# Fourteen columns of a graph attention's row gather move from GpSimd to SyncE, one row per transfer

## The diff under test

In 14 of the steps (15, 23, ..., 119) the last of the 13 columns is not gathered by GpSimd. SyncE reads the 128 row numbers of that column into SBUF, and over the eight steps from the start of that group of eight it loads 16 of them at a time into registers and starts 16 transfers of one row each into a separate buffer `pull`. ScalarE then copies the full column from `pull` into `G`. The buffer `pull` lies in the storage of one that is no longer used, and one of the iteration's lists of semaphores becomes two.

```diff
+EVERY = 8
+PULLED = [k for k in range(R + EVERY - 1, STEPS) if k % EVERY == EVERY - 1]
...
+        spent = sb("spent", [P, (JB * SB + 1) // 2])
+        junk2 = spent[:, :].bitcast(BF16)[:, 0:JB * SB].rearrange("p (j c) -> p j c", j=JB)
...
+        pull = spent[:, 0:2 * ROW].rearrange("p (a c) -> p a c", a=2)
+        nums = lastd[0:1, 0:2, :].bitcast(U32)
...
+        def gathers(steps):
+            return steps * T - sum(k < steps for k in PULLED)
...
+        def pull_numbers(sp, n):
+
+            if n < len(PULLED):
+                c = PULLED[n] * T + T - 1
+                with nc.allow_non_contiguous_dma(reason="a column's indices"):
+                    sp.dma_start(nums[0:1, n % 2, :], srcp.rearrange("(p c) -> c p", c=CW)[c:c + 1, :]).then_inc(s_nums, 16)
+
+        def pull_rows(sp, regs, n, part):
+
+            if part == 0:
+                sp.wait_ge(s_nums, 16 * (n + 1))
+                wait_count(sp, s_pulled, n - 1)
+            for p0 in range(part * P // EVERY, (part + 1) * P // EVERY, len(regs)):
+                sp.load(regs, nums[0:1, n % 2, p0:p0 + len(regs)])
+                for i, reg in enumerate(regs):
+                    sp.dma_start(pull[p0 + i:p0 + i + 1, n % 2, :], haug[bass.ds(sp.snap(reg), 1), :]).then_inc(s_pull[n % 4], 16)
+            if part == 0:
+                pull_numbers(sp, n + 1)
...
         def sync_attend(sp):
+            regs = [sp.alloc_register(f"pull{n}") for n in range(P // EVERY)]
+            pull_numbers(sp, 0)
             for k in range(R, STEPS + R):
...
                              G[:, k % R, :, :]).then_inc(s_st[k % R], 16)
+                if k // EVERY * EVERY + EVERY - 1 in PULLED:
+                    pull_rows(sp, regs, PULLED.index(k // EVERY * EVERY + EVERY - 1), k % EVERY)
...
+            def pulled(k):
+                n = PULLED.index(k)
+                act.wait_ge(s_pull[n % 4], 16 * P * (n // 4 + 1))
+                wait_count(act, s_st[k % R], 16 * (k // R))
+                nc.scalar.activation(G[:, k % R, T - 1, :], pull[:, n % 2, :], ACT.Copy).then_inc(s_pulled, 1)
...
                 weights(k)
+                if k + 1 in PULLED:
+                    pulled(k + 1)
...
-                for t in range(T):
-                    n = k * T + t
+                for t in range(T - (k in PULLED)):
+                    n = gathers(k) + t
...
                 if k == 0:
                     dve.wait_ge(s_fill, H)
+                if k in PULLED:
+                    dve.wait_ge(s_pulled, PULLED.index(k) + 1)
```

More of the change, by code:

```diff
@@ L40 @@
 LATE = STEPS - 5
+EVERY = 8
+PULLED = [k for k in range(R + EVERY - 1, STEPS) if k % EVERY == EVERY - 1]
+assert P % EVERY == 0
 SB = 403
@@ L381, in attention @@
         JB = 3
-        junk2 = sb("junk2", [P, JB, SB], BF16)
+        spent = sb("spent", [P, (JB * SB + 1) // 2])
+        assert 2 * ROW <= (JB * SB + 1) // 2
+        junk2 = spent[:, :].bitcast(BF16)[:, 0:JB * SB].rearrange("p (j c) -> p j c", j=JB)
         sign1 = sb("sign1", [P, NS])
@@ L488, in attention @@
         s_idx = [sem(f"s_idx{n}") for n in range(2)]
+        s_nums = sem("s_nums")
+        s_pull = [sem(f"s_pull{n}") for n in range(4)]
+        s_pulled = sem("s_pulled")
         s_st = [sem(f"s_st{u}") for u in range(R)]
@@ L514, in by_head @@
             return ap.rearrange("p (h l) -> p h l", l=L)
+        def gathers(steps):
+            return steps * T - sum(k < steps for k in PULLED)
         def gathered(eng, k):
             for q in range(FLY):
-                eng.wait_ge(s_g[q], 16 * (((k + 1) * T - q + FLY - 1) // FLY))
+                eng.wait_ge(s_g[q], 16 * ((gathers(k + 1) - q + FLY - 1) // FLY))
         def sync_prepare(sp):
@@ L1154, in scan_ffn @@
         ps_m = psum[:, 6 * 512:6 * 512 + C]
-        s_own = [sem(f"s_own{b}") for b in range(NF)]
+        s_own = [sem(f"s_own{n}") for n in range(2)]
         s_S = [sem(f"s_S{q}") for q in range(FLY)]
@@ L1205, in own_rows @@
                 t0, t1 = FT[b:b + 2]
-                sp.dma_start(own[:, b % 2, 0:t1 - t0, :], haug.rearrange("(p i) c -> p i c", i=NT)[:, t0:t1, :]).then_inc(s_own[b], 16)
+                sp.dma_start(own[:, b % 2, 0:t1 - t0, :], haug.rearrange("(p i) c -> p i c", i=NT)[:, t0:t1, :]).then_inc(s_own[b % 2], 16)
             def send(q):
@@ L1277, in own_tile @@
                 if i == 0:
-                    pool.wait_ge(s_own[b], 16)
+                    pool.wait_ge(s_own[b % 2], 16 * (b // 2 + 1))
                     pool.wait_ge(s_part, b + 1)
@@ L1337, in own_tile @@
                 if i == 0:
-                    act.wait_ge(s_own[b], 16)
+                    act.wait_ge(s_own[b % 2], 16 * (b // 2 + 1))
                     act.wait_ge(s_part, b + 1)
@@ L1519, in all_weighted @@
                 ch.add(gathered(b, 0, n))
-                dve.wait_ge(s_own[b], 16)
+                dve.wait_ge(s_own[b % 2], 16 * (b // 2 + 1))
                 own_rows(b, OWN_ACT[b], n).then_inc(s_scaled, 1)
```

## The computation

```python
h = (x @ W).reshape(n, HEADS, HID)               # 4 heads of 64
e = leaky_relu(a_src[src] + a_dst[dst], 0.2)
m = segment_max(e, dst); num = exp(e - m[dst])
alpha = num / segment_sum(num, dst)[dst]
out = segment_sum(alpha[:, :, None] * h[src], dst)
...
x = x + gnn(layernorm(x)); x = x + ffn_30_times(layernorm(x))
```

## Where the time went without the edit

| what | value |
|---|---|
| median of three runs | 4033.66 us |
| the profiled execution, its own time | 4025.99 us |
| its span | 4024.2 us |
| VectorE busy | 3062.2 us (76%) |
| GpSimd busy | 3010.0 us (75%) |
| ScalarE busy | 2417.8 us (60%) |
| TensorE busy | 1563.1 us (39%) |
| gathers of the attention, first to last issue | 170.6 to 2428.1 us |
| mean DMA traffic | 176 GB/s |

### Profiler output for the unedited kernel

How to read it: one execution, slowest core, us unless ns; L and a number is a source line. 1 busy time by engine, 2 the same in 40 slices (tenths; PEclk the granted TensorE clock), 3 DMA queues, 4 the chain that set the end, 5 groups by cost and what they waited for, 6 DMA issues and landing times.

```text
span 4024.2 us, 39061 instructions
## 1 busy us (share of the span) xinstructions
PE 1563.1 (39%) x7642; PEld 1338.5 (33%) x7642; DVE 3062.2 (76%) x7257; ACT 2417.8 (60%) x3681; POOL 3010.0 (75%) x2891
## 2 busy tenths in 40 slices
PE   3400000000000000000000002999999999999998
PEld 2300000000000000000000002788888888888877
DVE  7467586766868667686675776788988988888888
ACT  4334353443434444353343444779999999999987
POOL 7676676767667676676766763989998988998887
PEclk8755555555555555555555555999999999999999
DMA  6355565656556565565655653007777777677677
GB/s 201 113 176 194 179 211 175 213 184 200 200 169 222 175 204 193 175 227 165 207 193 178 212 189 134 15 20 181 189 183 183 179 178 182 173 174 176 170 187 178
DMA packets 622502, 709.96 MB, mean 176 GB/s; under 512 B 491274, under 2 KB 493355, under 8 KB 605863
## 3 DMA queue, kind: packets, MB, share of 16 engines
q1 hardware_dynamic: 536900, 476.12, 39.7%
q0 software_dynamic: 83824, 230.16, 19.9%
q10 hardware_dynamic: 1536, 1.18, 0.1%
HBM read 249.79 MB, written 347.14 MB: 148 GB/s over the span
## 4 chain that ended last, share of the span: by engine, by line
issue 22%; PE 22%; POOL 12%; ACT 11%; DVE 11%; DMA 9%; another core or an unknown queue 9%; SPq 2%; DVEq 0%; ACTq 0%; POOLq 0%
PE ps L1663 18%; POOL G L732 10%; ACT G L639 6%; DVE RS L968 4%; DMA turned<-hs 4%; DVE psum L949 2%; PE ps L1649 2%; DMA h2T<-turned 2%; DMA sums<-G 2%; POOL h L1288 2%; SPq L1216 2%; ACT hs L1385 1%; ACT th L1396 1%; DMA G<-haug,idx 1%
## 5 line engine op out<-in xcount | busy, mean ns | idle before, releaser
L732 POOL DMA_INDIRECT G<-haug,idx x1612 | 1529.4, 949 | 729.4 <-issue 491.5
L1663 PE MATMUL ps<-WT,h2T 128*128 128x256 f32 x5880 | 1345.8, 382 | 29.0 <-DMA h2T<-turned 27.0
L1663 PEld LDWEIGHTS ps<-WT,h2T 128*128 128x128 f32 x5880 | 1092.3, 191 | 183.9 <-DMA h2T<-turned 47.0
L968 DVE TENSOR_TENSOR_SCAN RS<-keep,psum 128x845 f32<-128x845 f32 x496 | 940.3, 1898 | 191.5 <-remote 149.6
L1288 POOL TENSOR_TENSOR h<-Hs,th 128x512 f32<-128x512 f32 (+1 forms) x750 | 936.4, 1259 | 133.3 <-ACT th L1396 127.9
L1053 PE MATMUL psum<-AD,ones 128*128 128x512 f32 x2 | 2.1, 1142 | 2282.6 <-DVE AD L1070 2282.6
L631 ACT ACTIVATE decay<-el,ZC 128x4 f32<-128x4 f32 x124 | 37.0, 299 | 1291.2 <-issue 493.1
L639 ACT ACTIVATE G<-RS 128x845 f32<-128x845 f32 x496 | 782.0, 1723 | 28.9 <-DVE RS L968 16.1
L1573 DVE SCALAR_TENSOR_TENSOR Hs<-ps,rs,b 128x256 f32<-128x256 f32 x1470 | 676.3, 460 | 156.4 <-PE ps L1663 143.7
L1053 PEld LDWEIGHTS psum<-AD,ones 128*128 128x128 f32 x2 | 0.5, 310 | 2282.9 <-DVE AD L1070 2282.9
L1555 DVE BATCH_NORM_STATS2 cst<-h 128x6 f32<-128x256 f32 x1470 | 546.9, 413 | 41.2 <-ACT h L1373 40.2
(11 more groups left out here) (164 smaller groups left out, 1199.9 us busy)
## 6 DMA issues: line engine op xcount, KB each, us to landing
sums<-G SPq DMA_DIRECT2D x124, 1716.0 KB
turned<-hs SPq DMA_DIRECT2D x424, 256.0 KB
G<-haug,idx POOLq DMA_INDIRECT x1612
h2T<-turned SPq DMA_TRANSPOSE x424
haug<-G SPq DMA_DIRECT2D x7, 924.0 KB
X<-x SPq DMA_DIRECT2D x7, 784.0 KB
own<-haug SPq DMA_DIRECT2D x5, 924.0 KB, 4.8
adz<-G SPq DMA_DIRECT2D x4, 830.5 KB
```

The costliest lines, as they stand in the source:

```text
L732: pool.indirect_dma_start(out=G[:, u, t, :], out_offset=None, in_=haug[:, :], in_offset=bass.IndirectOffsetOnAxis(ap=idx[:, i % 2, u * T + ...
L968: v.tensor_tensor_scan(RS[:, k % 2, h, :, :].rearrange("p f t -> p (f t)"), keep[:, k % 2, :, :].rearrange("p f t -> p (f t)"), ps_m[:, h, ...
L1663: last = nc.tensor.matmul(ps_g[q.u][:, a * C:(a + 1) * C], h2T[:, q.u, (a * 2 + k) * P:(a * 2 + k + 1) * P], WT[:, k, :], start=(k == 0), ...
```

## Measured

The kernel now needs 7.5% more time.

The kernel became slower: 4333.08 us (median of ten runs, 4323.9 to 4338.08) against 4031.72 us before (ten runs, 4018.78 to 4047.07). The ratio is 1.0745 with a 95% interval of 1.0726 to 1.0765, so about 301 us more. The profiled span grew from 4024.2 to 4331.6 us.

The account below looks back on a forecast made before the run. GpSimd's gather issue was taken to set the pace in most attention steps, stores in a third. The sum was 4033.7 - 17.5 (gathers) + 6 (gain kept back by stores) + 2 (late stores) = 4024 us, range 4008 to 4085.

Parts of the forecast that it names:

- The gain: GpSimd in the attention steps: 14 gathers fewer at 1.25 us, at most 17.5 us, of which 6 us stays behind at stores.
- The ordinary cost of a run of rows: SyncE, 16 one-row transfers a step: 0.5 to 0.7 us each, 8 to 11 us a run, plus 1 to 3 us reading registers.
- The step that failed: SyncE: a run fits into a mean step of 18.2 us, into a catching-up step of 12.75 us only just; some stores late.
- My term of 2 us for late stores: Stores on SyncE that start late behind the row transfers: a few us, entered as 2 us in the sum.
- The strongest way to a slower kernel: SyncE: 1.25 us a row, 22 us a run with register reads, paces 112 steps; about 4480 us; slower in all 0.31.
- the milder form: SyncE: 1 us a row makes stores 1 us late in most steps; about 4100 us; no chance of its own.

## Review

### Why the prediction was wrong

The main cause of the slowdown: in long stretches of GpSimd's gathers SyncE executes its instructions 0.70 us or a multiple apart (the slow grain below), and the change gave SyncE 49 more instructions in each of 112 steps. SyncE became the pace: a step takes 21.1 us instead of 18.3, and each of the 112 stores goes out 3 us or more after its rows are ready, 21.4 us in the median (0.03 us at most before). GpSimd waits for them: 576.6 us instead of 233.1 us, 343.5 us more, where the measured loss is 301 us (4333.08 against 4031.72). With the same SyncE program but GpSimd's gathers replaced by a memset the grain went, from 1067 to 24 of 5481 instructions. With the 14 columns fetched by one plain transfer each and 48 instructions a step that do nothing at all, the kernel took 4182.7 us against 4008.02 us without the 48.

- **The gain was right within what was measured.** I put it at 17.5 us for the 14 gathers, less 6 us kept back by stores. With the 14 gathers off GpSimd and their columns fetched by plain transfers of fixed rows, the kernel took 4008.02 us against 4015.34 us, 7 us less by the medians and 14 by the ratio of 0.9964, whose interval is 6 to 22 us.
- **The ordinary cost of a run of rows was not set too low, and it was the wrong number to use.** I estimated 8 to 11 us for a run of 16 row transfers and 1 to 3 us for reading their registers. With the gathers replaced by a memset, a run takes 6.98 to 7.09 us (0.42 us a row: address arithmetic of 44 ns, a move of 29 ns, an issue of 228 ns and the gaps) and the read 2.69 us.
- **The step that failed: that such a run fits into a mean step of 18.2 us with only a few late stores.** It took SyncE's pace for constant. The slow grain covers 1267 of 2261 us of the changed kernel's steps, 11.8 of the 21.1 us of each; a run that falls into it took 28.28 us, and the store behind it went out 29.2 us after its rows were ready. My term of 2 us for late stores should have been some 310 us (the 301 us of loss and the 7 to 14 us of gain).
- **The strongest way to a slower kernel had the place right and the reason wrong.** I saw SyncE as the pace, through 1.25 us for each row transfer, with 22 us and about 4 us more in each of 112 steps and 4480 us for the kernel; SyncE did become the pace, at 21.1 us, 2.8 us more. But a transfer costs nothing of the kind: 1792 of them from fixed rows, at 18 instructions a step, took 4053.11 us, 1.2% over the plain transfers. It is the number of instructions: 32 idle ones a step on top of those transfers brought 4279.97 us. I set the milder form at 4100 us and ended my range at 4085, below the 4333 us that came.
- **What could have been read before.** The timeline of the kernel before has an index load of SyncE with an issue of 0.70 us (at 1647.54), and a semaphore wait of 1.40 us (at 1645.45) for gathers that had long landed; a plain store's issue is 0.32 us. These were the grain, at work in the steps where the change put its instructions.

The loss is bounded by the pauses it makes: when GpSimd stands for a store, the grain ends a median of 4.5 us later, and SyncE then goes at 7 us a run. VectorE's idle time ahead of its scans and carries fell from 406.7 us (191.5 and 215.2) to 45.5 us (24.9 and 20.6), while its waits for gathers grew; whether the one made up for the other is not shown.

What stays open: by which path the gathers slow SyncE. Replacing them takes away their issue and their traffic at once, and no run split the two. The records of the changed kernel say a little: in 41 pauses of GpSimd of over 7 us that cut a slow stretch, the last packet of the gathers ends 1.5 us (median) after the last gather, and the grain goes on for another 3.1 us (median, never under 1.6), so it does not need a gather's data on its way. That it is not the supply of new instructions is shown by a loop of six turns over eight idle instructions, which at 4223.55 us cost no less than 48 of them in straight line (4182.7). With 16 transfers from fixed rows and 32 idle instructions a step, as many as the change has, the ratio was 1.0645; the change's last 1.0 point was not split between the register read and the address instructions. And each time here is of an execution whose span and clock were recorded, so the runs do not show whether recording has a part in the grain.

### What to carry to other kernels

Count instructions, not only transfers, before giving an engine that "only issues" more to do: beside a long train of GpSimd gathers SyncE got through one slow instruction in about 1.2 to 1.3 us, so some 14 in a step of 18 us, and whatever must leave on time (here the store that frees a buffer) stands in line behind them. Read the longest duration of the cheapest instructions, a register move or a wait already met: where the median is 29 ns and the maximum 1425 ns, as here, the engine is being held, and a cost taken from the medians does not hold. Check also which step a late instruction belongs to: SyncE was not one instruction late here but more than a step behind.

### What the runs showed of the hardware that was not expected

VectorE is held beside the gathers too, already before the change. In the kernel before some steps take 25.2 us, as between these two stores in the timeline of SyncE's queue:

```profile
1644.75 0.32 SPq L566 DMA_DIRECT2D sums<-G  x1
...
1669.94 0.32 SPq L566 DMA_DIRECT2D sums<-G  x1
```

In such a step VectorE stands before its carry and its first scan without a gather or a store that it waits for:

```profile
1672.79 1.02 DVE L958 SCALAR_TENSOR_TENSOR psum<-RS,decay,psum 128x65 f32<-128x65 f32 x4 [5.33 <-remote]
...
1678.39 1.92 DVE L968 TENSOR_TENSOR_SCAN RS<-keep,psum 128x845 f32<-128x845 f32 x1 [4.47 <-remote]
```

With the changed kernel's gathers replaced by a memset those waits are gone; the page of that kernel has:

```profile
L1011 DVE TENSOR_TENSOR_SCAN RS<-keep,psum 128x845 f32<-128x845 f32 x496 | 940.2, 1898 | 0.2
...
L1001 DVE SCALAR_TENSOR_TENSOR psum<-RS,decay,psum 128x65 f32<-128x65 f32 x492 | 125.6, 322 | 0.2
```

So the 191.5 and 215.2 us of idle time at these two lines before the change go with the gathers as well, though not by a wait for their data. With 16 transfers a step from fixed rows, 79 of the 86 such waits over 1 us overlap slow instructions of SyncE. Yet the two do not always come together: the changed kernel has 1267 us of the slow grain and only 45.5 us of these waits.

Reading 16 registers from SBUF takes SyncE 2.69 us, 168 ns each. The Trainium skill, page "Runtime: NRT & Kernel Launch", section "Instruction fetch mechanics", puts a register load at about 200 ns each even in bulk; the trace here, a load from SBUF, lies a little below.
